# A perceiver block on one Trainium2 core: four changes of order in the latent attention and in the linear attention behind it

## The chip, the cores and the metric

The kernel runs on one NeuronCore of a Trainium2 chip. The metric is the device time of one execution in microseconds (us). The kernel before took 675.29 us (median of three runs, 675.13 to 676.29). PE is the matrix engine, PEld its weight loads, DVE the vector engine, ACT the scalar engine, POOL the GpSimd engine, SP the engine that here only issues transfers. Each engine works through its own list of instructions in order. They meet only in semaphores: an instruction waits until a counter has reached a value, and another one raises that counter when it is done.

## The reference

The input is x, 16 batches of 64 rows of 256 numbers, and a context of 16 batches of 1024 rows. Six blocks follow one another, each adding its result to x. The change touches the first two:

```python
x = x + _L0_xattn_ref(_layernorm(x), ctx_1024, ctx_1024, mask, ...)   # cross attention, 16 heads of 16
x = x + _L0_attn_ref(_layernorm(x), ...)                              # linear attention, 16 heads of 64
x = x + _L0_ffn_ref(_layernorm(x), ...)                               # product with signs of a weight, clipped
x = x + _L1_xattn_ref(...)
x = x + _L1_attn_ref(...)
x = x + _L1_ffn_ref(...)

# _L0_xattn_ref
scores = q @ k^T / sqrt(16); scores = where(mask, scores, -1e9)
out = softmax(scores) @ v @ Wo + bo
# _L0_attn_ref
q, k = layernorm over the 64 numbers of each head; S = cumsum(k v^T)
out = (q_t @ S_t for each t) @ Wo^T
```

The mask lets through only a window of the context, which the kernel finds on the chip (160 columns here), so that each of the 16 batches is a small attention of 64 rows against 160 columns with 16 heads.

## The kernel before

Everything that the change touches is in the function `stage_abc`, which computes the first three blocks. It writes out the program of each engine by hand (`block.sync`, `block.gpsimd`, `block.scalar`, `block.vector`, `block.tensor`), so the order of the lines is the order of the work on each engine. There is no planner.

**The loop over batches** (b from 1 to 15, about the first 155 us of the trace; batch 0 goes through a generic loop ahead of it). Four PSUM banks `s_bank[0..3]` hold the scores of the 16 heads in four groups j. For one b the engines do:

- PE (L985 to L1031): the score products `scores` (L865) onto banks in which a mask was laid before, then for the batch before, b-1, the transposes of its probabilities `turn_b(b-1, 0)` and `turn_b(b-1, 1)` (L874), with the values of b (L847) between them, the keys of b+1 (`keys`, L841, bank `k_bank`), the last values (L852), `turn_b(b-1, 2)` (L879), and then `masks` (L858): four bf16 products of 320 columns that lay the mask of batch b+1 into the four score banks. Mask j may overwrite bank j only when the exponentials of b have read it, so PE waits on `T["probs"]`, which ACT raises once per j. Then, for odd b over 2, `project` (L954), the output product for two finished batches into `v_bank`; `lengths` (L946); and `weigh_b` (L887, L892), probabilities times values of b-1. The next scores follow.
- DVE (L721 to L747): per j the row maxima `peaks` (L632) and a minimum (L728) that gives ACT its bias, between them the copies of the transposed probabilities `turned` (L629), the sums, and `finish_` (L691 to L698). At the end of an iteration come, by the number of b, three fillers: `normed` (L558, even b), `center` (L715 to L719, b from 6 to 13, which takes the mean out of a slice of the weights of the next block), and `add` (L705 to L709, odd b), which waits for `project` of the same iteration, adds it to x and takes its statistics.
- ACT (L445 to L458): per j two exponentials (L390, each followed by the readout of its row sum), then `values_out` (L400, copy of the values out of `v_bank`) and `keys_out` (L396, copy of the keys of b+1 out of `k_bank` into `ks`, which the next scores read). In b = 1 a product of the bias, `bvwo` (L455), is copied out as well.

**The loop over tiles** (t from 0 to 8, L504 to L545 on ACT, L768 to L809 on DVE, L1106 to L1179 on PE) computes the linear attention of eight tiles of 128 rows. The queries of tile t are projected into `q_banks` by PE (`dense`, L976), squared (L466) and given their roots (L471, L473) by ACT, scaled by DVE (L762), transposed by PE (L1056) back into `q_banks`, and copied out with gain and bias by ACT (`turned`, L478, raising `U["qt"]`); the keys go the same way through `k_banks`. PE may project the queries of tile t+1 only when `U["qt"]` of tile t is there, because both use `q_banks`:

```python
                if 0 < t < NT:
                    pe.wait_ge(U["xt"], t + 1)
                    pe.wait_ge(U["qt"], t)
```

Of the kernel before, what the change touches and what calls it, by code (L numbers as in the profile page):

```python
# [146 lines left out]
def stage_abc(nc, c):  # L147
# [6 lines left out]
    with stage_semaphores(nc) as ctx:  # L154
# [239 lines left out]
        def keys_out(act, p, out_sem):  # L394
            for k in range(KC):
                i = act.activation(ks[:, p, k, :], k_bank[:, k * KW:(k + 1) * KW], ACT.Identity, bias=c.col("a_bk", k))  # L396
            i.then_inc(out_sem, 1)

        def values_out(act, p, out_sem):
            act.activation(vs[:, p, :], v_bank[:, 0:D + S], ACT.Copy).then_inc(out_sem, 1)  # L400

        @block.scalar
        def _(act):
# [39 lines left out]
                rstd2(N_, lnv[:, t:t + 1], w.rs[:, t:t + 1], t + 1)  # L443

            for b in range(1, B):  # L445
                if b > 3 and b % 2 == 0:
                    rstd_tile(NB, (b - 4) // 2)
                for j in range(4):
                    act.wait_ge(T["nm"], 4 * (b - 1) + j + 1)
                    exps(act, j, b % 2, T["probs"])  # L450
                act.wait_ge(T["v"], b)
                values_out(act, b % 2, T["vev"])
                if b == 1:
                    act.wait_ge(z["bvproj"], 1)
                    act.activation(bvwo[:, :], t_bank[:, 0:D], ACT.Copy).then_inc(z["bvwo"], 1)  # L455
                if b < B - 1:
                    act.wait_ge(T["k"], b + 1)
                    keys_out(act, (b + 1) % 2, T["kev"])  # L458
            for t in range(2):
# [15 lines left out]
            def turned(dst, banks, ready, done, gname, bname, t):  # L475
                act.wait_ge(ready, t + 1)
                for i in range(2):
                    a = act.activation(dst[:, 4 * i:4 * i + 4, :].rearrange("p a n -> p (a n)"), banks[i][:, :],  # L478
                                       ACT.Identity, scale=c.col(gname, 0), bias=c.col(bname, 0))
                a.then_inc(done, 1)  # L480
# [14 lines left out]
                        src.rearrange("p (t a r n) -> p t a r n", t=2, r=2, n=HD)[:, :, :, r, :], ACT.Copy)  # L495
                a.then_inc(W["out"], 1)

            def values_copied(t):
                act.wait_ge(U["vproj"], t + 1)
                for i in range(2):  # L500
                    a = act.activation(v[t % 2][:, i * 512:(i + 1) * 512], v_banks[i][:, :], ACT.Copy)
                a.then_inc(U["v"], 1)

            for t in range(NT + 1):  # L504
                if t < NT:
                    squares(0, q_banks, U["qproj"], U["qsq"], t)
                if 0 < t <= NT:
                    turned(kt, t_banks, U["ktp"], U["kt"], "b_kg", "b_kb", t - 1)
                if t == NT:
                    for i in range(4):  # L510
                        fill_out(i)
                if t < NT:
                    roots(0, U["qss"], U["qln"], U["qrs"], t)
                    squares(1, k_banks, U["kproj"], U["ksq"], t)
                    if t == 0:
                        values_copied(t)
                        turned(qt, q_banks, U["qtp"], U["qt"], "b_qg", "b_qb", t)
                    roots(1, U["kss"], U["kln"], U["krs"], t)
                    if t > 0:
                        values_copied(t)  # L520
                if 0 < t <= NT:
                    act.wait_ge(U["av"], 4 * t)
                    for i in range(2):
                        a = act.activation(otb[:, :, 64 * i:64 * i + 64], t_banks[i][:, :].rearrange("p (a n) -> p a n", n=S), ACT.Copy)  # L524
                    a.then_inc(U["ot"], 1)
                if t == NT:
                    fill_out(4)
                    fill_out(5)
                if 0 < t < NT:
                    turned(qt, q_banks, U["qtp"], U["qt"], "b_qg", "b_qb", t)  # L530
                if 1 < t < NT - 1:
                    act.wait_ge(C["xtp"], t - 1)
                if 0 < t < NT - 1:
                    x_out(xtb[:, (t + 1) % 2, :, :], k_banks[1][:, 0:256], U["xtp"], U["xt"], t + 2)
                if t > 1:
                    x_out(xtc[:, t % 2, :, :], k_banks[1][:, 256:512], C["xtp"], C["xt"], t - 1)
                if t == NT:
                    fill_out(6)
                    fill_out(7)
                if t == 0:  # L540
                    rstd_tile(NB, 7)
                if 0 < t < NT:
                    rstd_tile(NC_, t - 1)
                if 1 < t < NT:
                    rstd_tile(ND, t - 2)  # L545

        @block.vector
        def _(dve):
# [172 lines left out]
            for b in range(1, B):  # L721
                for j in range(4):
                    dve.wait_ge(Tsc[j], b)
                    peaks(j, b % 2, None, T["neg"])
                    if b > 1 and j % 2:
                        turned(b - 1, j // 2)
                    dve.wait_ge(T["neg"], 4 * (b - 1) + j + 1)
                    dve.tensor_tensor(nms[:, b % 2, j, :], negmx[:, b % 2, j, :], nm[:, b, 2 * j:2 * j + 2],  # L728
                                      ALU.min).then_inc(T["nm"], 1)
                    if j == 1 and b > 1:  # L730
                        sums(b - 1)
                if b > 1:
                    finish_(b - 2)
                    turned(b - 1, 2)
                if b > 3 and b % 2 == 0:
                    normed(NB, xn, (b - 4) // 2, (b - 4) // 2 + 1)
                if 5 < b < 14:
                    if b == 6:
                        dve.wait_ge(s_bw, 64)
                    center((b - 6) // 4, (b - 6) % 4)  # L740
                if b > 2 and b % 2:
                    add((b - 3) // 2, v_bank)
                if b == 14:
                    dve.wait_ge(s_cw, 16)
                    dve.tensor_scalar(wt[:, :, :], wt[:, :, :], 0.0, 2.0, ALU.is_ge, ALU.mult).then_inc(C["sign"], 1)
                    dve.wait_ge(C["sign"], 1)
                    dve.tensor_scalar(wt[:, :, :], wt[:, :, :], 1.0, None, ALU.subtract).then_inc(C["binary"], 1)  # L747
# [64 lines left out]
        def _(pe):  # L812
# [172 lines left out]
            for b in range(1, B):  # L985
                pe.wait_ge(T["kev"], b)
                scores(first_query(b), b % 2, Tsc)
                if b == 1:
                    values(ct[:, 1, :, :])
                    tail_values(ct[:, 1, :, :], T["v"])  # L990
                    pe.wait_ge(s_wo, 48)
                    pe.wait_ge(z["const"], CONST_BVB)
                    for k in range(KC):
                        m = pe.matmul(t_bank[:, 0:D], bvb[:, k, :], wo[:, k, :], start=(k == 0), stop=(k == KC - 1))
                    m.then_inc(z["bvproj"], 1)
                else:
                    if b == 2:
                        pe.wait_ge(z["bvwo"], 1)
                    turn_b(b - 1, 0)
                    if b > 3 and b % 2 == 0:  # L1000
                        pe.wait_ge(T["xout"], (b - 2) // 2)
                    pe.wait_ge(T["vev"], b - 1)
                    ctx_ready(pe, b)
                    values(ct[:, b, :, :])
                    turn_b(b - 1, 1)
                if b < B - 1:
                    ctx_ready(pe, b + 1)
                    pe.wait_ge(T["kev"], b)
                    keys(ct[:, b + 1, :, :], T["k"])
                if b > 1:  # L1010
                    tail_values(ct[:, b, :, :], T["v"])
                    turn_b(b - 1, 2)
                if b < B - 1:
                    for j in range(4):
                        pe.wait_ge(T["probs"], 4 * (b - 1) + j + 1)
                        masks(j, mw)
                else:
                    for t in range(2):
                        pe.wait_ge(NB["xn"], t + 1)
                        turn_tile(k_bank[:, 256 * t:256 * t + 256], t, U["xtp"])  # L1020
                if b == 1:
                    pe.wait_ge(L["folded"], steps_ + 1)
                    pe.nop(nofuse=True)
                else:
                    pe.wait_ge(T["ot"], b - 1)
                if b > 2 and b % 2:
                    pe.wait_ge(T["vev"], b)
                    project((b - 3) // 2, v_bank)
                lengths(b - 1)
                if b > 1:  # L1030
                    weigh_b(b - 1)  # L1031
# [1752 lines left out]
```

## Time and profile before

| what | number |
|---|---|
| time, median of three runs | 675.29 us |
| time of the profiled execution | 675.13 us |
| its span in the profile | 673.4 us |
| PE busy | 600.9 us, 89% |
| PE weight loads busy | 447.8 us, 66% |
| DVE busy | 382.2 us, 57% |
| ACT busy | 337.2 us, 50% |
| POOL busy | 128.2 us, 19% |
| granted PE clock, mean of the span | 0.951 |

### The profile page before, as it was taken

The numbers are of one execution on the slowest core, as the hardware profiler recorded it, in microseconds if no ns is written. First come the engines' busy times: TensorE is split into PE (matmuls) and PEld (weight loads), VectorE is DVE, ScalarE is ACT, GpSimd is POOL, SyncE is SP. The second block draws the span as 40 slices with busy tenths as digits, with TensorE's granted clock in tenths as the row PEclk, the third lists the DMA queues.
The fourth block names the chain that finished last, engine by engine and source line by source line (L and its number), as shares of the span: only waits on it lengthen the run. The fifth ranks groups of instructions, "written<-read, shape, count | busy, mean of one in ns | idle before, by whom it ended". The sixth has DMA issues, their size and how long they took to land. (4 is left out here: it accounts for less than half of the span.)

```text
span 673.4 us, 20482 instructions
## 1 busy us (share of the span) xinstructions
PE 600.9 (89%) x8420; PEld 447.8 (66%) x8420; DVE 382.2 (57%) x911; ACT 337.2 (50%) x927; POOL 128.2 (19%) x193
## 2 busy tenths in 40 slices
PE   4789999989999999999777998989699995799995
PEld 2467677765466666656656765465589885799995
DVE  6546788884634554452367885779564974011211
ACT  2346655662545445544246864665376345354552
POOL 2002111101100000000222443431650213211121
PEclk9979999999999999999878999999699996799998
DMA  5960000002500000000230000000012072694000
GB/s 157 281 248 2 3 2 2 3 18 93 106 1 1 2 1 2 1 2 1 62 109 2 2 3 2 0 3 2 3 39 90 1 250 92 210 375 169 28 27 26
DMA packets 32716, 40.78 MB, mean 61 GB/s; under 512 B 8030, under 2 KB 27999, under 8 KB 32384
## 3 DMA queue, kind: packets, MB, share of 16 engines
q1 hardware_dynamic: 28960, 32.51, 15.0%
q0 software_dynamic: 1664, 5.43, 2.5%
q10 hardware_dynamic: 2016, 1.78, 0.9%
q8 instruction: 54, 0.88, 0.5%
q14 instruction: 22, 0.18, 0.1%
HBM read 35.33 MB, written 4.90 MB: 60 GB/s over the span
## 5 line engine op out<-in xcount | busy, mean ns | idle before, releaser
L390 ACT ACTIVATE a_pr<-a_bank,a_nms 128x160 f32<-128x160 f32 x128 | 49.1, 390 | 41.5 <-DVE a_nms L728 38.3
L2519 ACT ACTIVATE f_hb<-de_ps,cols 128x128 f32<-128x128 f32 x96 | 35.3, 367 | 49.5 <-PE de_ps L2631 43.0
L632 DVE TENSOR_REDUCE a_negmx<-a_bank 128x2 f32<-128x320 f32 x64 | 30.5, 477 | 18.9 <-PE a_bank L865 18.9
L2591 DVE TENSOR_SCALAR f_xts<-de_ps 128x256 f32 x12 | 5.1, 425 | 57.0 <-PE de_ps L2623 57.0
L410 ACT ACTIVATE a_lnv<-ln_mv,a_eps 128x1 f32<-128x1 f32 (+1 forms) x23 | 6.8, 295 | 55.1 <-DVE ln_mv L554 55.1
L360 POOL TENSOR_TENSOR a_spr<-a_linv,a_hm 128x128 f32<-128x128 f32 x32 | 12.1, 398 | 113.9 <-DVE a_linv L681 101.1
L629 DVE COPY a_pt<-a_bank 128x512 f32<-128x512 f32 (+1 forms) x48 | 28.5, 594 | 7.9 <-PE a_bank L874 5.3
L1972 DVE SCALAR_TENSOR_TENSOR e_cv<-de_ps,cols,e_cv 128x1008 f32<-128x1008 f32 (+2 forms) x24 | 29.6, 1246 | 4.1 <-ACT e_cv L1789 3.5
L791 DVE TENSOR_TENSOR x<-x,a_bank 128x256 f32<-128x256 f32 x8 | 3.4, 421 | 48.9 <-PE a_bank L1170 48.9
L1254 POOL MEMSET d_eps<- 128x1 f32 x3 | 0.2, 98 | 160.3 <-POOLq L81 160.3
L976 PE MATMUL a_bank<-b_wq,a_xtb 128*128 128x512 f32 x64 | 28.9, 595 | 1.6 <-ACT a_ct L478 1.6
L2180 PE MATMUL de_ps<-e_ht,e_wqkv 128*128 128x512 f32 x64 | 30.4, 628 | 0.0
L976 PE MATMUL a_bank<-b_wv,a_xtb 128*128 128x512 f32 x64 | 29.9, 607 | 0.0
L1170 PE MATMUL a_bank<-b_wo,a_pr 128*128 128x256 f32 x128 | 29.6, 384 | 0.1
L874 PE MATMUL a_bank<-ident,a_pr 128*128 128x128 f32 x128 | 21.3, 291 | 8.6 <-DVE a_pt L629 5.4
L976 PE MATMUL a_bank<-b_wk,a_xtb 128*128 128x512 f32 x64 | 29.0, 593 | 0.0
L757 DVE TENSOR_REDUCE a_ss<-a_qbd 128x16 f32<-128x1024 f32 x16 | 19.4, 1215 | 13.8 <-ACT a_qbd L466 13.8
L762 DVE TENSOR_TENSOR a_qbd<-a_bank,a_rss 128x512 f32<-128x512 f32 x32 | 20.6, 686 | 10.8 <-ACT a_rss L473 10.8
L1170 PEld LDWEIGHTS a_bank<-b_wo,a_pr 128*128 128x128 f32 x128 | 23.7, 190 | 3.8 <-ACT a_pr L524 0.6
L874 PEld LDWEIGHTS a_bank<-ident,a_pr 128*128 128x128 f32 x128 | 14.2, 146 | 17.9 <-ACT a_pr L390 10.6
L466 ACT ACTIVATE a_qbd<-a_bank 128x512 f32<-128x512 f32 x32 | 17.4, 594 | 17.2 <-PE a_bank L976 17.2
L1272 POOL TENSOR_TENSOR d_pr<-d_pr,d_linv 128x512 f32<-128x512 f32 x16 | 17.2, 1099 | 43.6 <-DVE d_linv L1390 43.6
(423 smaller groups left out, 1542.7 us busy)
## 6 DMA issues: line engine op xcount, KB each, us to landing
f_w<-in_f_w SPq DMA_DIRECT2D x8, 1024.0 KB, 11.1
a_ct<-in_ctxt SPq DMA_DIRECT2D x15, 160.0 KB, 4.6
slots<-a_zero POOLq DMA_DIRECT2D x1, 2210.0 KB, 12.9
d_v<-in_f_w SPq DMA_DIRECT2D x2, 1024.0 KB, 6.4
e_gate<-in_f_w SPq DMA_DIRECT2D x2, 1024.0 KB, 8.0
f_xs<-slots ACTq DMA_DIRECT2D x12, 130.0 KB, 2.1
rows<-in_rows SPq DMA_DIRECT2D x1, 1096.0 KB, 8.3
x<-in_x SPq DMA_DIRECT2D x2, 512.0 KB, 5.4
```

Source lines behind the costliest of these rows:

```text
L390: i = act.activation(pr[:, p, j, k, :], s_bank[j][:, k * KW:(k + 1) * KW], ACT.Exp, bias=nms[:, p, j, k:k + 1], accum_out=rsum[:, p, 2 * j ...
L466: a = act.activation(sq[g][:, i * 512:(i + 1) * 512], banks[i][:, :], ACT.Square)
L629: dve.tensor_copy(pt[:, a:a + n, :].rearrange("p a n -> p (a n)"), src[:, 0:n * P]).then_inc(done, 1)
L632: dve.tensor_reduce(negmx[:, p, j, :], s_bank[j][:, 0:KC * KW].rearrange("p (k n) -> p k n", n=KW), AXX, ALU.max, negate=True).then_inc(ne ...
L757: dve.reduce_sum(ss[:, g, :], sq[g].rearrange("p (h n) -> p h n", n=DA), AXX).then_inc(done, 1)
L762: a = dve.tensor_tensor(dst[:, i * 512:(i + 1) * 512].rearrange("p (h n) -> p h n", n=DA), banks[i][:, :].rearrange("p (h n) -> p h n", n=DA),
L874: m = pe.transpose(dst[:, (2 * jj + k) * P:(2 * jj + k + 1) * P], pr[:, p, 2 * g + jj, k, 0:KM], c.ident[:, :])
L976: m = pe.matmul(banks[i][:, :], xtb[:, t % 2, kk, :], wx[:, kk, i * 512:(i + 1) * 512], start=(kk == 0), stop=(kk == KC - 1))
L1170: m = pe.matmul(k_banks[0][:, 0:D], otb[:, a, :], bwo[:, a, :], start=(a == 0), stop=(a == 7))
L1972: a = dve.scalar_tensor_tensor(o_[:, :, back:S], src[:, :, 0:S - back], c.col("e_cw", 4 * m + 3 - back), o_[:, :, back:S], ALU.mult, ALU.add)
L2180: a = pe.matmul(ps[:, at + 512 * g:at + 512 * g + 512], wqkv[:, kk, m * P:(m + 1) * P], ht[:, kk, 512 * g:512 * g + 512], start=(kk == 0), ...
L2519: act.activation(hb[:, m, :], bank[m % 4][:, 0:P], ACT.Gelu, bias=c.col("f_b1", e * FC + m)).then_inc(z["act"], 1)
```

## The change

Four edits, all of them of order; no computation is added or left out.

1. **ACT, b = 1.** The copies `values_out`, `bvwo` and `keys_out` come before the eight exponentials instead of behind them. All other b stay.
2. **ACT, tile 0.** The copy `turned` of the queries moves from ahead of the second `roots` to behind `roots` and behind the copies of the values (which themselves came before `turned`, and now come after `roots`).
3. **DVE, odd b.** `add` comes ahead of `center`. Both occur in b = 7, 9, 11 and 13.
4. **PE, b = 1 to 14.** Four waits, one ahead of each mask product, become one wait for all four groups of exponentials ahead of the first.

```diff
             for b in range(1, B):
+                if b == 1:
+                    act.wait_ge(T["v"], 1)
+                    values_out(act, 1, T["vev"])
+                    act.wait_ge(z["bvproj"], 1)
+                    act.activation(bvwo[:, :], t_bank[:, 0:D], ACT.Copy).then_inc(z["bvwo"], 1)
+                    act.wait_ge(T["k"], 2)
+                    keys_out(act, 0, T["kev"])
                 if b > 3 and b % 2 == 0:
                     rstd_tile(NB, (b - 4) // 2)
                 for j in range(4):
                     act.wait_ge(T["nm"], 4 * (b - 1) + j + 1)
                     exps(act, j, b % 2, T["probs"])
-                act.wait_ge(T["v"], b)
-                values_out(act, b % 2, T["vev"])
-                if b == 1:
-                    act.wait_ge(z["bvproj"], 1)
-                    act.activation(bvwo[:, :], t_bank[:, 0:D], ACT.Copy).then_inc(z["bvwo"], 1)
-                if b < B - 1:
+                if b > 1:
+                    act.wait_ge(T["v"], b)
+                    values_out(act, b % 2, T["vev"])
+                if 1 < b < B - 1:
                     act.wait_ge(T["k"], b + 1)
                     keys_out(act, (b + 1) % 2, T["kev"])
...
                 if t < NT:
                     roots(0, U["qss"], U["qln"], U["qrs"], t)
                     squares(1, k_banks, U["kproj"], U["ksq"], t)
-                    if t == 0:
-                        values_copied(t)
-                        turned(qt, q_banks, U["qtp"], U["qt"], "b_qg", "b_qb", t)
                     roots(1, U["kss"], U["kln"], U["krs"], t)
-                    if t > 0:
-                        values_copied(t)
+                    act.wait_ge(U["vproj"], t + 1)
+                    for i in range(2):
+                        a = act.activation(v[t % 2][:, i * 512:(i + 1) * 512], v_banks[i][:, :], ACT.Copy)
+                    a.then_inc(U["v"], 1)
...
-                if 0 < t < NT:
+                if t < NT:
                     turned(qt, q_banks, U["qtp"], U["qt"], "b_qg", "b_qb", t)
...
                     normed(NB, xn, (b - 4) // 2, (b - 4) // 2 + 1)
+                if b > 2 and b % 2:
+                    add((b - 3) // 2, v_bank)
                 if 5 < b < 14:
                     if b == 6:
                         dve.wait_ge(s_bw, 64)
                     center((b - 6) // 4, (b - 6) % 4)
-                if b > 2 and b % 2:
-                    add((b - 3) // 2, v_bank)
...
                 if b < B - 1:
+                    pe.wait_ge(T["probs"], 4 * b)
                     for j in range(4):
-                        pe.wait_ge(T["probs"], 4 * (b - 1) + j + 1)
                         masks(j, mw)
```

## Rows read from the trace of the kernel before

**Rows 1.** Busy time by engine in stretches; then granted clock, transfers' share, GB/s.
```profile
46.60:154.70 108.10, 101.72 (x1700) 75.31 (x1700) 88.04 (x275) 63.78 (x278) 16.79 (x37) 1.00 0.02 5
171.90:330.00 158.10, 157.11 (x1542) 101.05 (x1542) 71.88 (x136) 74.46 (x171) 0.00 (x0) 1.00 0.04 8
```
**Rows 2.** Timeline, batch 7: start, length, engine, line, what, count, idle before and releaser.
```profile
87.41 0.63 PE L874 MATMUL a_bank<-ident,a_pr 128*128 128x128 f32 x4 [0.38 <-DVE a_pt L629]
...
89.92 0.72 PE L858 MATMUL a_bank<-a_mw,identb 128*128 128x320 bf16 x4
...
89.96 0.20 ACT L390 ACTIVATION_READ_ACCUMULATOR a_pr<-a_bank,a_nms 128x1 f32 x1
...
90.48 0.68 DVE L715 TENSOR_REDUCE a_wm<-b_wq 128x8 f32<-128x512 f32 x1
...
90.58 1.10 PE L954 MATMUL a_bank<-a_wo,a_ot 128*128 128x256 f32 x4
...
92.01 0.41 DVE L707 TENSOR_TENSOR x<-x,a_bank 128x256 f32<-128x256 f32 x1
...
92.92 0.18 DVE L554 BATCH_NORM_AGGREGATE ln_mv<-ln_st 128x2 f32<-128x6 f32 x1
...
93.82 0.49 DVE L632 TENSOR_REDUCE a_negmx<-a_bank 128x2 f32<-128x320 f32 x1 [0.72 <-PE a_bank L865]
```
**Rows 3.** Timeline of PE, batch 7: the last of its four masks.
```profile
90.34 0.30 PE L858 MATMUL a_bank<-a_mw,identb 128*128 128x320 bf16 x1
```
**Rows 4.** Timeline, batch 1.
```profile
42.31 0.40 ACT L390 ACTIVATE a_pr<-a_bank,a_nms 128x160 f32<-128x160 f32 x1 [8.10 <-DVE a_nms L728]
...
43.89 1.25 PE L841 MATMUL a_bank<-a_ct,a_wk 128*128 128x160 f32 x8
...
45.19 0.24 ACT L390 ACTIVATION_READ_ACCUMULATOR a_pr<-a_bank,a_nms 128x1 f32 x1
...
45.48 0.10 PEld L858 LDWEIGHTS a_bank<-a_mw,identb 128*128 128x128 bf16 x1 [0.27 <-ACT a_pr L390]
...
45.72 0.43 PE L946 MATMUL a_bank<-a_i,a_spr 128*32 128x64 f32 x16
45.86 0.74 ACT L396 ACTIVATE a_ks<-a_bank,cols 128x160 f32<-128x160 f32 x2
46.65 0.84 PE L865 MATMUL a_bank<-a_ks,a_qbd 32*128 32x160 f32 x16 [0.49 <-ACT a_ks L396]
```
**Rows 5.** Timeline, tile 0 of the loop over tiles.
```profile
168.59 1.09 ACT L501 ACTIVATE a_ct<-a_bank 128x512 f32<-128x512 f32 x2 [1.73 <-PE a_bank L976]
168.96 1.21 DVE L757 TENSOR_REDUCE a_ss<-a_qbd 128x16 f32<-128x1024 f32 x1
...
170.33 1.44 ACT L478 ACTIVATE a_ct<-a_bank,cols 128x512 f32<-128x512 f32 x2 [0.65 <-PE a_bank L1056]
171.67 0.30 ACT L471 ACTIVATE a_lss<-a_ss,a_eps 128x16 f32<-128x16 f32 x1
...
172.00 0.22 ACT L473 ACTIVATE a_rss<-a_lss 128x16 f32<-128x16 f32 x1
```
**Rows 6.** Timeline of PE alone: pieces of work that came after a stall.
```profile
171.92 0.67 PE L976 MATMUL a_bank<-b_wq,a_xtb 128*128 128x512 f32 x1 [1.63 <-ACT a_ct L478]
...
352.63 1.17 PE L1511 MATMUL de_ps<-d_pt,d_v 64*32 64x64 f32 x64 [2.09 <-ACT d_pt L1305]
...
419.10 0.58 PE L2166 MATMUL de_ps<-e_wab,e_ht 128*128 128x8 f32 x4 [1.46 <-PEq L81]
...
581.37 0.69 PE L2623 MATMUL de_ps<-ident,f_xsn 128*128 128x128 f32 x2 [3.02 <-ACT f_xsn L2509]
581.85 3.62 PE L2641 MATMUL de_ps<-e_lt,f_hb 128*128 128x256 f32 x8
...
589.82 1.89 PE L2641 MATMUL de_ps<-e_lt,f_hb 128*128 128x256 f32 x8
```
**Rows 7.** Busy time in a stretch, as in the first group, with its granted clock.
```profile
352.00:358.50 6.50, 5.87 (x106) 4.81 (x107) 1.72 (x3) 1.79 (x5) 1.22 (x2) 0.50 0.01 3
```

More of the change, by code:

```diff
@@ L496, in fill_out @@
                 a.then_inc(W["out"], 1)
[L498 to L502, printed above, removed]
             for t in range(NT + 1):
```

## The prediction

> **What bounds the kernel now.** I read the timeline by stretches of busy time first, then single iterations, then the waits of PE. In the loop over batches PE is busy 101.7 of 108.1 us, in the loop over tiles 157.1 of 158.1 us, both at granted clock 1.00 [rows 1]. So PE sets the pace in both, and whatever makes it start later is paid in full unless a stall that it already has swallows the delay. The reader is to look for these stalls. In an iteration of the batch loop there is one of note: 0.38 us before the second group of transposes, for a DVE copy [rows 2], and that copy is queued on DVE behind the row maxima of the new scores. One round of the dependence is: scores on PE, maxima and copy on DVE, then transposes, keys, masks, project, lengths, weigh on PE, and scores again. DVE idles 0.72 us ahead of the maxima in the odd batch shown [rows 2]; ACT waits for DVE's biases. Neither the first stall nor the maxima have slack against a later PE.
>
> **Edit 4, one wait ahead of the masks.** The last readout of the exponentials ends at 89.96 + 0.20 = 90.16, while the first mask starts at 89.92 and the last at 90.34 [rows 2, 3]. So the masks follow each other at (90.34 - 89.92) / 3 = 0.14 us, and today three of the four run while ACT finishes. In b = 1 the weight load of the fourth mask starts at 45.48, 0.05 us after the readout's end at 45.43 [rows 4]; with that delay the first mask can now start at 90.21, 0.29 us later than before, and the last at 90.63. What is queued behind it on PE (project, lengths, weigh, scores) moves by the same 0.29 us: project starts 0.24 us after the last mask [rows 2, 3]. The other batches from 2 to 14 show the same pattern, so 13 x 0.29 = 3.8 us. Fewer waits save nothing visible: 0.14 us is the pitch with a wait on each. Below: no gain is possible, since the last mask waited for the same last exponential before; the smallest loss is three masks less the last one's slack, 3 x 0.14 - 0.13 = 0.29 us again, and if half a DVE wait hides it, 0.2 us (2.6 in all). Above: 0.1 us more of start-up each, 5.1 us. I take 3.8.
>
> **Edit 1, batch 1.** Before, the exponentials run from 42.31 to 45.43, 3.12 us, already without gaps after the first [rows 4]. Now they are queued behind `keys_out`, which waits for the keys that PE ends at 43.89 + 1.25 = 45.14. `keys_out` then starts at 45.2, takes 0.7, the exponentials start at 45.9 and end at 49.0. PE has nothing to do from 45.14 until then, because masks, lengths and scores of batch 2 are all queued behind the one wait. Masks from 49.07, the last at 49.49, lengths at 49.73, scores of batch 2 some 0.2 us later, at 49.95, against 46.65 before: 3.3 us. The 0.49 us that scores waited for `ks` [rows 4] is already inside the 46.65. `bvwo` and the values are out sooner, but nobody on the path waits for them. With the old four waits this edit would cost almost the same, less three masks. Bounds: 3.0 (shorter copies) to 3.8 (slower release). This includes edit 4's share in batch 1.
>
> **Edit 3, add ahead of center.** Center takes 92.01 - 90.48 = 1.53 us from its start to the next one's; add with its statistics takes to 92.92 + 0.18 = 93.10, so 1.09. Project ends at 90.58 + 1.10 = 91.68 [rows 2]. Today center fills the time in which DVE would wait for project. Now DVE waits from about 90.57 to 91.73, then works 1.09 + 1.53 and is free at 94.35. The maxima start at 93.82 now: 0.53 us later, and this moves the copy for which PE stalls. 4 x 0.53 = 2.1 us. The bounds: nothing less than 0.4 each (0.72 us of idleness is already used up), 0.65 each if the release is slow: 1.6 to 2.6. It does not matter to edit 4, since maxima, exponentials and PE's stall all move together.
>
> **Edit 2, tile 0.** PE stalls 1.63 us ahead of 171.92 for the copy of the queries [rows 5, 6]. The copy runs from 170.33 for 1.44 us. In the new order ACT first waits for the sum of squares, which ends at 168.96 + 1.21 = 170.17, then does two roots (0.30 and 0.22 us, some 0.46 until the next can start), then the value copies (1.09 us, about 1.0 until the next start), and starts the copy at about 170.21 + 0.46 + 1.0 = 171.67: 1.34 us later. PE's stall becomes 3.0 us. The keys' roots and their scaling come over 1 us sooner, but the transposes that want them come after the eight projections that are now late. So 1.3 us, bounds 0.9 to 1.6. It is not absorbed: behind it PE is busy 157.1 of 158.1 us [rows 1].
>
> **The clock.** The two stalls, 3.9 us in batch 1 and 3.0 us in tile 0, are longer than any that PE has between 42 and 329 us. Over the whole trace of before, every stall of 2.08 us or more after PE's first work (seven: 2.81, 2.54, 2.09, 2.08, 3.23, 2.35, 3.02) has the clock at 0.50 (1.2 GHz) around its end, the stall of 2.09 us at 352.63 for one [rows 6, 7]; of those from 1.46 to 1.81 us four left it at 1.00, and the one of 1.46 at 419.10 [rows 6] did not. After 352.63 and after 581.37 the clock stayed low for about 6 us. The cost of it: eight products of 128x256 take 3.62 us behind the stall of 3.02 and 1.89 us later, at full clock [rows 6]. So products of that kind lose half of the low time. I expect 4 to 6 us of work at the lower clock behind each stall. In tile 0 this is dense work: 2.3 us lost (bounds 0, if it holds, and 3.3). In batch 2 a part of the round is DVE's, so I take 0.4 of 5 us = 2.0 us (0 to 3.0), less 0.3 us because edit 4's delay is hidden in that round. The Trainium skill ("TensorE: Matmul & The Clock Gate", section Terms) gives the penalty as the throttled time times one minus the clock's share, which is half; by it batch 2 would lose 2.5 us in place of 2.0, and the sum would be 0.5 us higher. [...]
>
> **The sum.** 3.3 + 3.8 + 2.1 + 1.3 = 10.5 us of order, 2.0 + 2.3 - 0.3 = 4.0 us of clock, 14.5 in all. The profiled execution took 675.1 us (span 673.4 and 1.7 around it), 0.2 under the median of 675.3. 675.1 + 14.5 = 689.6.
>
> **Rivals.**
> - The clock falls in one of the two places only. For: tile 0's stall of 3.0 us comes behind dense work, and the one case of 1.46 us shows that length alone doesn't decide. Against: all seven longer ones. 675.1 + 10.5 + 2 = 687.6 us.
> - It falls at neither: 675.1 + 10.5 = 685.6 us.
> - It stays low for 10 us or more, as after a run of stalls in stage starts. Against: both places have continuous work behind the stall. About 695 us.
> - The late masks are mostly hidden, because DVE and not the last mask releases what comes next; then 3.8 becomes about 0, and with the rest near its low bounds 683 us. Against: project follows the last mask by only 0.24 us [rows 2, 3], as the next group does in batches without a project.
> - The other side: everything behind the tile loop is met at another moment, and the stalls of 1.5 to 2.5 us in the later blocks don't lower the clock any more. The mean granted clock of 0.951 over 673.4 us leaves 33 us of clock lost; if more than a third of that (over 10.5 us) came back, the kernel would be no slower, with half of it about 671 us. For: the stall of 1.46 us that did lower it. Against: the stalls of 2 us and more did it each time.
>
> **Chances.** Both fall 0.55, one 0.25, neither 0.08, long low 0.04, masks hidden 0.05, the other side 0.03. From these: slower by over 0.2% (what a measurement of this kernel can tell, 1.4 us) 0.95, within 0.02, faster 0.03. The forecast is the likeliest case, 689.6; its own range is 687 to 693. The range for 8 in 10 reaches down to the cases with less clock: 685 to 693.
>
> **What would show it.** Four masks starting only after the last readout, and every round from scores to scores longer by 0.3 us, the four with a center behind an add by 0.8. A hole of 3.9 us on PE ahead of the masks of batch 2, with the exponentials behind `ks`. DVE idle over 1 us ahead of each add, and center right ahead of the maxima. A stall of 3.0 us at the first dense product of tile 1. Granted clock under 1.00 near both. The forecast is wrong if the rounds keep their length, if the hole is under 3 us, or if the clock stays at 1.00 in both places.

## The result and the profile after

The changed kernel takes 685.01 us (median of four runs, 683.7 to 689.1) against 675.21 us (674.61 to 676.29) before: a ratio of 1.0162, 95% interval 1.0121 to 1.0201, so 8 to 14 us slower (the ratio is not the quotient of the two medians, which is 1.0145). Its profiled execution took 684.5 us with a span of 682.7 us, against 675.1 and 673.4: 9.4 us. The forecast was 689.6 us with a range of 685 to 693; the time lies at the range's lower edge, and below the 687 to 693 that the prediction gave for its own case.

The executions of one kernel differ by more than the few runs ahead of the prediction showed. Of 21 executions of the changed kernel the fastest took 681.5 us and the slowest 689.5, with a median of 686.1; over all comparisons of this study the kernel before ran from 669.2 to 677.8 us, with a median of 674.5: by all executions the change costs 11.6 us. One execution of the kernel before (790.4 us) and two of edit 4 alone (687.9 and 1187.7 us) were in a slow state and are in no median, ratio or range here. The mean granted clock goes with it, and a part below takes this up.

The span of the changed kernel splits into these shifts against before, read at the start of a piece of work in both timelines:

| from ... to | before | after | longer by |
|---|---|---|---|
| scores of batch 1 to scores of batch 2 | 6.28 | 10.14 | 3.86 |
| round of batch 2 | 7.20 | 8.42 | 1.22 |
| rounds of batches 4, 6 | 7.20 | 7.49 | 0.29 each |
| rounds of batches 8, 10, 12, 14 | 7.19 to 7.20 | 7.97 | 0.77 each |
| rounds of batches 3, 5, 7, 9, 11, 13 | 8.25 | 8.36 | 0.11 each |
| PE's stall in tile 0 | 1.63 | 2.93 | 1.30 |

From the scores of batch 1 to those of batch 15 that is 9.40 us, with the stall of tile 0 10.7 us. 0.7 us go off because batch 1 begins sooner in this execution (39.64 against 40.37; it is no gain of the change, since in seven kernels of the experiments whose program up to there is that of before it begins at 39.2 to 41.0), and 0.7 us come back in the later blocks, whose clock was low at other moments. The sum is the 9.3 us of the span.

The timeline of the changed kernel in batch 1 and the start of batch 2 (start and length in us, engine, line; the line numbers of PE and DVE are lower by two than in the kernel before):

```profile
42.98 1.25 PE L839 MATMUL a_bank<-a_ct,a_wk 128*128 128x160 f32 x8
...
44.27 0.68 ACT L396 ACTIVATE a_ks<-a_bank,cols 128x160 f32<-128x160 f32 x2 [0.70 <-PE a_bank L839]
44.84 0.40 ACT L390 ACTIVATE a_pr<-a_bank,a_nms 128x160 f32<-128x160 f32 x1
...
47.70 0.26 ACT L390 ACTIVATION_READ_ACCUMULATOR a_pr<-a_bank,a_nms 128x1 f32 x1
...
48.02 1.25 PE L856 MATMUL a_bank<-a_mw,identb 128*128 128x320 bf16 x4 [3.79 <-ACT a_pr L390]
...
49.20 0.66 PE L944 MATMUL a_bank<-a_i,a_spr 128*32 128x64 f32 x16
...
49.78 1.46 PE L863 MATMUL a_bank<-a_ks,a_qbd 32*128 32x160 f32 x16
```

Busy time by engine in a stretch, then the granted clock, of the same kernel:

```profile
47.00:53.70 6.70, 5.68 (x44) 4.07 (x45) 2.38 (x8) 2.40 (x13) 0.21 (x1) 0.50 0.01 2
```

These answer to [rows 4]. The copy of the keys now comes first, the eight exponentials behind it, and PE stands for 3.79 us until the last readout at 47.96. Then its clock is at 0.50: the four masks take 1.25 us where four at full clock take 0.72 [rows 2], the scores 1.46 in place of 0.84 [rows 4].

Batch 7 of the changed kernel, which answers to [rows 2]:

```profile
92.57 0.63 PE L872 MATMUL a_bank<-ident,a_pr 128*128 128x128 f32 x4 [0.39 <-DVE a_pt L627]
...
95.12 0.20 ACT L390 ACTIVATION_READ_ACCUMULATOR a_pr<-a_bank,a_nms 128x1 f32 x1
95.21 0.43 ACT L400 ACTIVATE a_vs<-a_bank 128x320 f32<-128x320 f32 x1
...
95.37 0.72 PE L856 MATMUL a_bank<-a_mw,identb 128*128 128x320 bf16 x4 [0.23 <-ACT a_pr L390]
...
95.79 0.76 PEld L952 LDWEIGHTS a_bank<-a_wo,a_ot 128*128 128x128 f32 x4
95.93 1.03 PE L952 MATMUL a_bank<-a_wo,a_ot 128*128 128x256 f32 x4
...
97.06 0.42 DVE L705 TENSOR_TENSOR x<-x,a_bank 128x256 f32<-128x256 f32 x1 [1.34 <-PE a_bank L952]
...
98.08 0.65 DVE L713 TENSOR_REDUCE a_wm<-b_wq 128x8 f32<-128x512 f32 x1
...
99.58 0.48 DVE L630 TENSOR_REDUCE a_negmx<-a_bank 128x2 f32<-128x320 f32 x1
...
101.40 0.63 PE L872 MATMUL a_bank<-ident,a_pr 128*128 128x128 f32 x4 [0.86 <-DVE a_pt L627]
```

Three things are to be seen. The masks start 0.05 us after the last readout (95.32 to 95.37). DVE idles 1.34 us ahead of add, then runs add and center, and the maxima start with no idle time in front of them: DVE and no longer PE's scores (which end at 99.09) sets their start. The next copy that PE waits for is late by this, and PE's stall grows from 0.39 to 0.86 us: 0.47 us. And project follows the masks at once: its weights load at 95.79, when those of the masks (0.39 us from 95.37) have just ended. In the kernel before there was a gap of 0.25 us ahead of them, and they started when the copy of the values into `vs`, for which project waits, had just ended at 90.48:

```profile
90.05 0.43 ACT L400 ACTIVATE a_vs<-a_bank 128x320 f32<-128x320 f32 x1
...
90.55 0.73 PEld L954 LDWEIGHTS a_bank<-a_wo,a_ot 128*128 128x128 f32 x4 [0.25 <-issue]
```

### The profile page after: what moved, and what is told of

It is laid out like the page before. It is cut to its first block and busy times, and to the rows that moved or that the text cites. A ratio compares the mean times of both kernels' runs of the same rounds, so it can differ in the third digit from the quotient of the medians.

```text
span 682.7 us, 20482 instructions
## 1 busy us (share of the span) xinstructions
PE 600.2 (88%) x8420; PEld 447.7 (66%) x8420; DVE 381.8 (56%) x911; ACT 337.6 (49%) x927; POOL 128.2 (19%) x193
## 3 DMA queue, kind: packets, MB, share of 16 engines
q10 hardware_dynamic: 2016, 1.78, 0.9%
## 5 line engine op out<-in xcount | busy, mean ns | idle before, releaser
L360 POOL TENSOR_TENSOR a_spr<-a_linv,a_hm 128x128 f32<-128x128 f32 x32 | 12.1, 398 | 123.3 <-DVE a_linv L679 110.5
L390 ACT ACTIVATION_READ_ACCUMULATOR a_pr<-a_bank,a_nms 128x1 f32 x128 | 25.5, 199 | 0.0
## 6 DMA issues: line engine op xcount, KB each, us to landing
slots<-a_zero POOLq DMA_DIRECT2D x1, 2210.0 KB, 12.1
```

The lines of the kernel that those rows point to most:

```text
L390: i = act.activation(pr[:, p, j, k, :], s_bank[j][:, k * KW:(k + 1) * KW], ACT.Exp, bias=nms[:, p, j, k:k + 1], accum_out=rsum[:, p, 2 * j ...
```

## Experiments

Each edit was first done alone on the kernel before. The medians of the four lie 5.3, 1.3, 2.4 and 2.3 us above that kernel's, 11.3 us together, against 11.6 for the changed kernel over all its executions: within the noise the edits add up.

**Edit 1 alone.** The edit is the first part of the diff above, the four waits stay.

> Edit 1 alone, with the four waits of before. Theory (a PE stall in batch 1, then PE at the lower clock): scores of batch 2 come about 3.4 us later after those of batch 1, the round of batch 2 is longer by about 1 us because the clock is 0.50 in it, and no later round changes; so 4.5 us by the start of the tile loop, and 4 to 6 us in the time. Rival (the stall alone costs): 3.4 us and a round of 7.2 us in batch 2.

Measured: 679.86 us against 674.51, ratio 1.0078 (1.0060 to 1.0097). Batch 1 to batch 2 takes 9.68 us, +3.40; the round of batch 2 takes 8.98, +1.78; no later round changes. 5.2 us by batch 15. The timeline of PE in this kernel, batch 1:

```profile
46.88 0.31 PE L863 MATMUL a_bank<-a_mw,identb 128*128 128x320 bf16 x1 [1.52 <-ACT a_pr L390]
47.64 0.31 PE L863 MATMUL a_bank<-a_mw,identb 128*128 128x320 bf16 x1 [0.44 <-ACT a_pr L390]
48.39 0.45 PE L863 MATMUL a_bank<-a_mw,identb 128*128 128x320 bf16 x1 [0.44 <-ACT a_pr L390]
49.14 0.45 PE L863 MATMUL a_bank<-a_mw,identb 128*128 128x320 bf16 x1 [0.31 <-ACT a_pr L390]
```

Busy time by engine in a stretch, then the granted clock, of the same kernel:

```profile
48.50:55.00 6.50, 6.19 (x47) 4.62 (x47) 3.00 (x10) 3.00 (x16) 1.19 (x3) 0.50 0.01 3
```

With four waits the hole is broken up: 1.52 us and then three of 0.31 to 0.44, each mask at the pace of the exponentials. The clock falls all the same and stays at 0.50 to about 55 us. The stall alone doesn't explain 5.2 us: the rival falls.

**Edit 2 alone.** The second part of the diff.

> Edit 2 alone. Theory: PE stalls 2.9 us in place of 1.6 ahead of the first queries of tile 1, and the clock falls there in some executions and stays up in others, because it depends on the moment. So 1.3 us where it stays up, 3.5 to 4.5 us where it falls, and executions of the same kernel that differ by 2 to 3 us with the granted clock. Rival 1 (it never falls): 1.3 us in every execution. Rival 2 (it always falls, as forecast): 3.6 us in every one.

Measured: 675.85 us against 674.51, ratio 1.0033 (1.0009 to 1.0058); executions from 671.2 to 678.3. In the profiled one PE's stall is 2.92 us and the clock stays up at it, so 1.3 us there, as forecast. This trace can't tell whether it falls in the slower ones; a later run, of the changed kernel with a filler, shows such a fall. That it always falls (rival 2) is excluded.

**Edit 3 alone.** The third part.

> Edit 3 alone. Theory: rounds of batches 8, 10, 12 and 14 longer by 0.47 us each, as in the changed kernel, because the row maxima wait for DVE and PE then for the copy; 1.9 us by the tile loop, 1.9 us in the time. Rival (a part of the 0.47 comes from the late masks): less than 0.3 us each, about 1 us.

Measured: 676.88 us against 674.51, ratio 1.0037 (1.0019 to 1.0054). The rounds of batches 8, 10, 12 and 14 take 7.67 to 7.68 us in place of 7.20, all others are unchanged: 4 x 0.48 = 1.9 us. The rival falls: the late masks have no part in it.

**Edit 4 alone.** The fourth part.

> Edit 4 alone. Theory: even batches 0.30 us longer, odd batches from 3 on only 0.11, since their project product was already held by the copy of the values and absorbs 0.18; in batch 1 three masks of 0.14 us are late as well but scores wait for the keys' copy, which ends later anyway: nothing. 7 x 0.30 + 6 x 0.11 = 2.8 us. Rival (as forecast): 0.29 in each of 13, 3.8 us.

Measured: 676.80 us against 674.51, a ratio of 1.0020 whose interval (0.9996 to 1.0044) includes no change, so the verdict is taken from the trace: even rounds 7.49, odd ones 8.35 to 8.36, +0.29 and +0.11, 2.7 us from batch 2 to batch 15. The forecast's 13 x 0.29 is the rival, and it falls.

**Three late masks.** A smaller dose of edit 4, on the kernel before:

```diff
                     for j in range(4):
-                        pe.wait_ge(T["probs"], 4 * (b - 1) + j + 1)
+                        if j < 2:
+                            pe.wait_ge(T["probs"], 4 * (b - 1) + (1, 4)[j])
                         masks(j, mw)
```

> The kernel before with two waits: mask 0 when the first group of exponentials is done, masks 1 to 3 only when all four are. So the last mask is 0.14 us earlier than with the single wait. Theory (the odd batches' project product was held by the copy of the values, so there 0.18 us of lateness is free): even rounds 7.20 + 0.15 = 7.35, odd rounds from 3 on unchanged at 8.25; 1.0 us over the loop. Rival (every late mask costs): 0.15 in odd rounds too, 2.0 us.

Measured: even rounds 7.35 to 7.36, odd rounds 8.25, 1.1 us from batch 2 to 15; the time of 674.82 against 674.34 (ratio 1.0007, 0.9977 to 1.0037) can't tell it. One mask less behind the last exponential gives back the 0.14 us in even rounds, and in odd rounds the whole price is gone: there the first 0.15 to 0.18 us of lateness are free. In this kernel too the weights of project start 0.08 us behind the end of the values' copy (91.80):

```profile
91.37 0.43 ACT L400 ACTIVATE a_vs<-a_bank 128x320 f32<-128x320 f32 x1
...
91.88 0.73 PEld L954 LDWEIGHTS a_bank<-a_wo,a_ot 128*128 128x128 f32 x4
```

With the whole of edit 4 they start 0.16 us behind it (copy from 91.38 for 0.43, weights at 91.97): there the masks have become what is waited for.

**Work in the stalls.** On the changed kernel, transposes whose result nobody reads, so that PE is busy while it waits:

```diff
+                if b == 1:
+                    pe.wait_ge(z["bvwo"], 1)
+                    for _i in range(28):
+                        pe.transpose(t_bank[:, 0:P], xn[:, 0, 0:P], c.ident[:, :])
                 if b < B - 1:
                     pe.wait_ge(T["probs"], 4 * b)
...
+                if t == 1:
+                    for _i in range(20):
+                        pe.transpose(o_bank[:, 384:512], c.ident[:, :], c.ident[:, :])
                 if 0 < t < NT:
                     pe.wait_ge(U["xt"], t + 1)
                     pe.wait_ge(U["qt"], t)
```

> The changed kernel with 28 transposes of no use (into a bank nobody reads then) in PE's stall of batch 1, about 3 us of work in a stall of 3.8. Theory (the clock fell because of this stall, and its price is about 0.6 us in the late masks and lengths and 0.9 us in the next round): granted clock 1.00 through 40 to 55 us, round of batch 1 about 9.5 in place of 10.14 and that of batch 2 about 7.5 in place of 8.42; 1.5 us faster than the changed kernel, 684.5 against its 686. Rival (the clock falls anyway, or the transposes delay the masks): rounds as in the changed kernel or longer.

> The changed kernel with 20 transposes of no use in PE's stall of tile 0, about 2.2 us of work in 2.9. Theory (in some executions the clock falls at this stall, which costs 2 to 3 us there): the slowest executions, 688 to 689.5, disappear, and the median falls by 1 to 1.5 us. Rival (the clock never falls there, and the spread of the changed kernel comes from the later blocks): same median and same spread as the changed kernel, 681.5 to 689.5.

> Both fillers. Theory: what is left over the kernel before is order alone: 3.3 (batch 1) + 2.7 (masks) + 1.9 (add first) + 1.3 (tile 0) = 9.2 us, less what a shifted moment gives or takes in later blocks; 683.7 at a median of before of 674.5. Rival (fillers do nothing): 686.

Measured in the traces: with the filler in batch 1 the rounds of batches 1 and 2 take 9.45 and 7.49 us in place of 10.14 and 8.42, 1.6 us less, and the clock is 1.00 there. With both fillers they are 9.20 and 7.49. With the filler in tile 0 alone, which leaves batch 1 as it was, they are 10.58 and 8.93, longer than in the changed kernel: with the same stall in batch 1 the two rounds took 1.0 us more in one trace than in another, both with the clock at 0.50 behind it. The first of these kernels, whose stall in tile 0 was left empty, happened to catch there what the forecast had described. Its timeline of PE, the masks of batch 1 and the first products of tile 1:

```profile
48.15 0.72 PE L856 MATMUL a_bank<-a_mw,identb 128*128 128x320 bf16 x4 [0.73 <-ACT a_pr L390]
...
180.33 5.32 PE L974 MATMUL a_bank<-b_wq,a_xtb 128*128 128x512 f32 x8 [2.93 <-ACT a_ct L483]
```

Busy time by engine in a stretch, then the granted clock, of the same kernel:

```profile
43.00:49.00 6.00, 5.27 (x56) 4.67 (x56) 0.26 (x2) 4.07 (x19) 0.00 (x0) 1.00 0.14 46
...
180.30:183.60 3.30, 3.27 (x4) 1.51 (x5) 0.41 (x1) 0.43 (x2) 0.00 (x0) 0.50 0.95 194
```

The changed kernel at the same place, after the same stall, in its own profiled execution, timeline of PE:

```profile
181.88 3.67 PE L974 MATMUL a_bank<-b_wq,a_xtb 128*128 128x512 f32 x8 [2.93 <-ACT a_ct L483]
```

Busy time by engine in a stretch, then the granted clock, of the same kernel:

```profile
181.90:185.30 3.40, 3.40 (x8) 1.53 (x9) 0.41 (x1) 0.38 (x2) 0.00 (x0) 1.00 0.98 201
```

The same eight products behind the same stall of 2.93 us take 5.32 us in one execution and 3.67 in the other, at granted clock 0.50 and 1.00. So the fall at tile 0 is real, costs 1.65 us of the 3.3 us at the lower clock, and comes in some executions only.

The kernel before had a stall that shows the same. Its 2.09 us ahead of 352.63 ended at clock 0.50, and the 64 products behind it took 1.17 us [rows 6, 7]. In the changed kernel the same stall ends at clock 1.00, and the same products take 0.85 us (timeline of PE, then busy time in a stretch):

```profile
362.52 0.85 PE L1509 MATMUL de_ps<-d_pt,d_v 64*32 64x64 f32 x64 [2.09 <-ACT d_pt L1303]
...
362.50:364.20 1.70, 1.68 (x80) 1.38 (x84) 0.00 (x0) 0.63 (x2) 0.61 (x1) 1.00 0.04 10
```

In the times all this is not to be seen: 686.28, 687.09 and 687.56 us, 6 executions each that spread over 683.6 to 693.5, against 686.1 for the changed kernel in an earlier comparison. Their ratios to the kernel before, 1.0201, 1.0185 and 1.0202, have intervals that overlap with that of the changed kernel. The expectations of 684.5 and 683.7 missed, and so did the one that the slowest executions would vanish with the filler of tile 0 (684.8 to 688.3; too few to say). The executions with fillers spent as long at the lower clock (67.2, 69.0 and 68.6 us in the mean) as those of the changed kernel (67.3), so what was saved in batch 1 is not to be seen in the whole. Whether that is chance, in so few executions, or comes of the fillers is open.

**Lengths first.** Two more kernels look for what absorbs the late masks in odd batches, by putting lengths between masks and project:

```diff
                 if b > 2 and b % 2:
+                    lengths(b - 1)
                     pe.wait_ge(T["vev"], b)
                     project((b - 3) // 2, v_bank)
-                lengths(b - 1)
+                else:
+                    lengths(b - 1)
```

> The kernel before, with lengths ahead of project in the odd batches, so that PE has 0.4 us of other work while the copy of the values ends. Theory (project was held by that copy): odd rounds fall from 8.25 by 0.1 to 0.2 us, even ones stay at 7.20; 0.6 to 1.2 us faster in the loop, perhaps not to be told in the time. Rival (nothing held project, the 0.24 us ahead of it is issue): odd rounds stay at 8.25.

> The same with edit 4's single wait. Theory (in the changed kernel the odd batches paid only 0.11 of 0.29 us because project absorbed the rest): with nothing left to absorb it, odd rounds are longer than those of lengths-first by the full 0.29, as even ones by 0.30. Rival (the masks cost odd batches less for another reason): odd rounds longer by 0.11 here too.

Measured: lengths first alone makes the odd rounds 8.38 to 8.39, longer by 0.14 and not shorter; the expectation missed (673.86 us against 674.58, ratio 0.9998, 0.9978 to 1.0019). With the single wait on top, odd rounds are 8.68 to 8.69 and even ones 7.49: +0.30 and +0.29 over the same kernel without it (678.52 us, ratio 1.0059, 1.0031 to 1.0087). So the absorption hangs on project standing directly behind the masks, as expected; but putting other work there buys nothing. The timeline of PE in the first of the two, batch 7, says why:

```profile
88.82 0.72 PE L858 MATMUL a_bank<-a_mw,identb 128*128 128x320 bf16 x4
...
89.47 0.27 PEld L946 LDWEIGHTS a_bank<-a_i,a_spr 128*32 128x32 f32 x16 [0.26 <-issue]
...
89.83 0.73 PEld L954 LDWEIGHTS a_bank<-a_wo,a_ot 128*128 128x128 f32 x4
...
90.89 0.38 PEld L887 LDWEIGHTS a_bank<-a_pt,a_vs 128*32 128x32 f32 x16 [0.33 <-issue]
```

Now lengths pays 0.26 us of issue behind the masks, and weigh 0.33 us behind project. In the kernel with the single wait too, the masks' weights load from 90.86 and those of lengths stand behind them with the same gap:

```profile
91.51 0.27 PEld L946 LDWEIGHTS a_bank<-a_i,a_spr 128*32 128x32 f32 x16 [0.26 <-issue]
```

So this gap is not a wait that late masks could hide. It comes where one group works on tiles of 128x128 and the next on tiles of 128x32 (the numbers with the star in the lines). Masks and project are both of 128x128, and behind late masks project has no gap at all. So the 0.25 us ahead of project in the kernel before are most likely a wait. Lengths first, with its gap of another kind, could not test what that wait was for.

**Work in the stall of batch 0.** On the kernel before, since its clock is low from about 31 to 41 us:

```diff
                 scores(lambda j, k: qw[32 * j:32 * j + 32, k, :], 0, Lsc)
+                pe.wait_ge(L["folded"], i + 1)
+                pe.nop(nofuse=True)
+                for _i in range(24):
+                    pe.transpose(o_bank[:, 384:512], xn[:, 0, 0:P], c.ident[:, :])
```

> The kernel before, with 24 transposes of no use in PE's stall of 2.8 us in batch 0 (the generic loop), where the clock is at 0.50 for the next 10 us. Theory (a stall lowers the clock and work in it keeps it up, as in batch 1 of the changed kernel): clock 1.00 from 30 to 42 us and scores of batch 1 some 1 to 2 us sooner; the time 1 us less, if later blocks don't take it back. Rival (the clock falls for the light work ahead of the stall): 0.50 as before.

> Both of the last: lengths first in the odd batches and work in the stall of batch 0. Theory: the gains of both, 1.6 to 3 us less than before. Rival: no difference to before that can be told, because the executions differ by 6 us with the clock of the later blocks.

Measured, with lengths as before: the clock stays at 1.00 there, and scores of batch 1 start at 38.77 (before: 40.37), those of batch 2 at 44.68 (46.65), so 2.0 us sooner. The timeline of PE in batch 0:

```profile
30.32 2.84 PE L928 MATMUL a_bank<-ident,a_xn 128*128 128x128 f32 x24
33.19 0.63 PE L874 MATMUL a_bank<-ident,a_pr 128*128 128x128 f32 x4
```

Busy time by engine in a stretch, then the granted clock, of the same kernel:

```profile
31.50:41.00 9.50, 7.58 (x113) 5.30 (x110) 6.06 (x21) 3.71 (x19) 0.75 (x2) 1.00 1.04 392
```

With lengths first as well, batch 1 begins at 37.90. The time of the first kernel: 674.21 us against 674.58, ratio 1.0005 (0.9979 to 1.0032), and with lengths first 673.49, ratio 0.9988 (0.9963 to 1.0012). No version could be told from the kernel before, so none that beats it was shown.

**The clock over all executions.** Each execution gives its time and its mean granted clock. If only the levels 1.00 and 0.50 occur, the time that PE spent at the lower one is 2 x (1 - mean clock) x span: in 78 executions of the kernel before, between 49 and 69 us. A straight line through them gives 0.33 us more time for 1 us more at the lower clock, with a correlation of 0.88. The 14 with a clock of 0.960 and above have a median of 671.4 us, the 22 with 0.953 and below 675.8. The 21 of the changed kernel lie on a line of slope 0.31; at 62 us of low clock the two lines stand at 684.4 and 674.9: 9.5 us for the change at equal clock. The changed kernel is also longer at the lower clock, 67.3 us in the mean against 59.4, and 7.9 x 0.33 = 2.6 us is an estimate of what that costs; the means of all executions differ by 12.1 us. The traces' rounds give for the order alone, with the clock held up, 3.2 us (batch 1, with the filler) + 2.7 + 1.9 + 1.3 = 9.1 us.

Where the spread comes from can be seen in a pair of traces. Behind the first product of tile 1 the program is the same in the kernel with lengths first and in that with the single wait on top. That stretch took 498.1 us in the one trace, at a mean clock of 0.96, and 506.9 in the other, at 0.94.

## Why the prediction was right where it was, and wrong where it was

The direction was as forecast, and so were the mechanisms of edits 1, 2 and 3; that of edit 4 held in the even batches only, and the clock fell in one of the two places. The 14.5 us were too many, against 9.8 between the medians, 9.4 in the profiled executions and 11.6 between the medians of all executions. That the measured time lies inside the range is in part luck: it does so by 0.01 us. Set against all executions, the order cost 9.5 us (the two lines at equal clock) where 10.5 were forecast, and the clock some 2.6 where 4.0 were. By its steps:

- **Edit 4, 3.8 us forecast, 2.7 measured.** The step that failed is that project's 0.24 us behind the last mask would stay, so that odd batches pay 0.29 like even ones. It paid 0.11. In the rows of before, project's weights start at 90.55, just behind the end of the values' copy at 90.48; in the changed kernel that copy ends at 95.64, ahead of project's weights by 0.15 us, and the gap is gone. The rival of hidden masks looked for a cover on DVE and in all batches; there is one in half of them, for 0.18 us. The runs show the absorption (the smaller dose, and lengths first with one wait). That the copy is what held project is my reading of the rows: its weights start 0.07 and 0.08 us behind the copy where they are held, while the other thing that project waits for, `ot`, was written by 90.23 (DVE L698), 0.32 us ahead. No run moves the copy alone.
- **Edit 3, 2.1 forecast, 1.9 measured**, by the mechanism that was named: maxima late, PE's stall for the copy 0.47 us longer.
- **Edit 1, 3.3 forecast for the order, 3.2 measured with the filler**, 3.4 alone. In both of the kernels compared for the 3.2 the clock was still low at the start of batch 1. Two that are at clock 1.00 throughout it, that with both fillers and that with work in batch 0, take 9.20 and 5.91 us: 3.3. The hole was forecast at 3.9 us and is 3.8.
- **Edit 2, 1.3 forecast, 1.30 measured.** Stall of 3.0 forecast, 2.93 measured.
- **The clock at batch 1, 2.0 less 0.3 forecast.** Against the kernel with the filler the fall costs 0.69 us in round 1 and 0.93 in round 2, 1.6 us here; with edit 1 alone the round of batch 2 paid 1.78. The sum came out right by two errors that cancel: the clock was low for 6.7 us and not 5, and this cost about a quarter of the time and not 0.4 of it. The clock fell in each of the three traces that had the stall unfilled (the changed kernel, edit 1 alone, the filler in tile 0).
- **The clock at tile 0, 2.3 forecast as the likeliest, nothing in the profiled execution.** This is the larger failed step. I took the seven stalls of 2.08 us and more that had the low clock around them as a rule; the same stall of 2.09 us left the clock at 1.00 in the changed kernel, and of three stalls of 2.92 or 2.93 us in tile 0 that were traced, one lowered the clock and two did not. So length does not decide by itself, and what does is open. The price was over-sized too: 1.65 us where it fell, because the clock was low for 3.3 us and not 4 to 6; half of it was lost, as forecast. The rival "in one place only" (687.6 us) is the case that came.
- **Later blocks.** The rival of the other side had a true core: the moment at which the later blocks are met changes what the clock takes there. In the profiled execution it gave back 0.7 us. That executions of one kernel spread over 8 us was not seen ahead, since the three runs of before lay within 1.2 us.

So 1.1 us of the excess are project's cover, 0.2 edit 3, 2.3 tile 0's clock, 0.7 given back later, and 0.7 an earlier start of batch 1; together 5.0 of the 5.2 us between 14.5 and the 9.3 of the spans. The rest is 0.1 each of edit 1 and of batch 1's clock.

## What to carry to other kernels

A wait moved ahead of a group of small products costs the part of the group that used to overlap the producer, less what the next instruction was waiting for anyway; read the wait behind the group before multiplying. Work that sits in front of an instruction that must wait is free; the same work behind it is paid as far as it outlasts its engine's idle time (0.48 us of the 1.53 of center). Where PE's stalls of 2 to 4 us come and go, compare timelines round by round, and take many executions: a gain of 2 us at one place is hard to see in a median of few when single executions differ by 8 us with the clock of other blocks.

## What the runs showed of the hardware

- The same stall of 2.93 us ahead of the same eight products left the granted clock at 1.00 in one execution and brought it to 0.50 in another; the products took 3.67 and 5.32 us. The same stall of 2.09 us ahead of the same 64 products ended at 0.50 in the kernel before and at 1.00 in the changed one; they took 1.17 and 0.85 us.
- PE work of no use in a stall kept the clock up each time it was tried (batch 0 and batch 1, two traces each): 24 transposes ahead of those of batch 0's first probabilities brought the later scores 2.0 us forward.
- A stall broken into 1.52, 0.44, 0.44 and 0.31 us with one mask of 0.3 us between them lowered the clock as the whole hole of 3.79 us did.
- Where PE went from work on tiles of 128x128 to tiles of 128x32, a gap of 0.17 to 0.33 us stood ahead of the weight loads (batches 7 and 8), also behind late masks; between masks and project, both of 128x128, there was none behind late masks.
- Over 78 executions of one kernel, a microsecond at the lower clock cost 0.33 us of time, less than the half that pure products pay (3.62 against 1.89 us, [rows 6]).
